# The causal mask of the transposed attention scores, moved from GpSimd to TensorE, with new orders of work

**Profiler page.** One profiled execution on the slowest core, in us unless ns is written; L12 is line 12 of the kernel. 1 busy time (PEld: TensorE's weight loads), 2 busy tenths in 40 slices (PEclk: granted clock), 3 DMA queues, 4 the chain that ended last, 5 costly groups with the idle time before them and its releaser, 6 DMA issues.

```text
span 793.4 us, 12779 instructions
## 1 busy us (share of the span) xinstructions
PE 612.6 (77%) x3776; PEld 359.0 (45%) x3781; DVE 621.0 (78%) x2537; ACT 369.5 (47%) x817; POOL 400.4 (50%) x555
## 2 busy tenths in 40 slices
PE   4484079829987799779977997799766986899884
PEld 2131034314444554455435554564344433656673
DVE  7489876996799599969998999799984999522532
ACT  3010026503662287237843784268522752586643
POOL 4010013502359645686569645874684436964543
PEclk9995558755899899899999999999997997999998
DMA  6212000031033000500151014200420102020030
GB/s 174 94 53 67 0 18 14 1 120 30 1 118 109 4 16 28 214 13 4 41 180 49 4 41 154 74 4 28 142 85 1 31 1 107 17 106 3 14 120 14
DMA packets 41626, 45.51 MB, mean 57 GB/s; under 512 B 4560, under 2 KB 39504, under 8 KB 39504
## 3 DMA queue, kind: packets, MB, share of 16 engines
q1 hardware_dynamic: 41552, 44.65, 17.0%
HBM read 23.14 MB, written 2.23 MB: 32 GB/s over the span
## 4 chain that ended last, share of the span: by engine, by line
PE 38%; DVE 35%; POOL 9%; issue 7%; ACT 5%; SPq 2%; DMA 1%; DVEq 1%; another core or an unknown queue 0%; ACTq 0%; POOLq 0%
DVE top L924 15%; PE y_ps L715 6%; PE s_ps L649 6%; PE t_ps L702 6%; POOL hid L589 3%; PE t_ps L772 3%; POOL hid L603 3%; DVE m_b L941 3%; DVE m_b L942 3%; PE s_ps L772 3%; ACT p_t L839 2%; DVE m_a L941 2%; PE s_ps L651 2%; PE s_ps L763 2%; PE s_ps L764 2%
## 5 line engine op out<-in xcount | busy, mean ns | idle before, releaser
L924 DVE MAX8 top<-s_ps 128x8 f32<-128x64 f32 (+4 forms) x1920 | 311.7, 238 | 57.2 <-PE s_ps L651 55.5
L839 ACT ACTIVATE p_t<-t_ps 128x512 f32<-128x512 f32 x307 | 173.2, 597 | 72.9 <-PE t_ps L702 68.1
L649 PE MATMUL s_ps<-k_st,q_st 72*128 72x128 bf16 (+3 forms) x512 | 158.3, 342 | 28.5 <-DVE top L924 13.7
L560 POOL TENSOR_SCALAR_AFFINE_SELECT p_t<-p_t 128x512 f32<-128x512 f32 x128 | 96.7, 776 | 102.4 <-ACT p_t L839 102.4
L589 POOL TENSOR_TENSOR hid<-silu,lin 128x256 f32<-128x256 f32 x108 | 99.6, 924 | 59.9 <-ACT lin L868 58.6
L702 PE MATMUL t_ps<-q_st,k_st 75*128 75x512 bf16 (+2 forms) x491 | 117.7, 317 | 14.5 <-ACT p_t L839 8.7
L603 POOL TENSOR_TENSOR hid<-hid,gate 128x256 f32<-128x256 f32 x128 | 108.6, 849 | 36.4 <-DVE hid L1106 28.8
L651 PE MATMUL s_ps<-mask_q,ident 128*128 128x128 bf16 x512 | 118.7, 243 | 0.0
L715 PE MATMUL y_ps<-p_t,v_pad 128*32 128x512 f32 (+3 forms) x1024 | 96.8, 478 | 15.4 <-POOL p_t L560 15.4
L649 PEld LDWEIGHTS s_ps<-k_st,q_st 72*128 72x128 bf16 x512 | 53.4, 105 | 95.4 <-DVE top L924 63.6
L772 PE MATMUL t_ps<-hid,wd 128*128 128x256 f32 x180 | 62.4, 430 | 34.4 <-POOL hid L603 31.7
(11 more groups left out here) (146 smaller groups left out, 986.9 us busy)
## 6 DMA issues: line engine op xcount, KB each, us to landing
gate<-gates_t SPq DMA_DIRECT2D x16, 1024.0 KB, 5.5
q_st<-parts SPq DMA_DIRECT2D x72, 128.0 KB
k_st<-parts SPq DMA_DIRECT2D x72, 128.0 KB
x_in<-in_L_attn_x SPq DMA_DIRECT2D x8, 256.0 KB, 3.0
x_res<-in_L_attn_x SPq DMA_DIRECT2D x8, 256.0 KB, 3.1
out<-f_summed SPq DMA_DIRECT2D x8, 256.0 KB, 2.2
wu<-in_L_ffn_w SPq DMA_DIRECT2D x1, 512.0 KB, 5.8
wv<-in_L_ffn_w SPq DMA_DIRECT2D x1, 512.0 KB, 6.7
```

What stands on the lines that cost most here:

```text
L560: last = nc.gpsimd.affine_select(out=on_diagonal, in_=on_diagonal, compare_op=ALU.is_ge, fill=0.0, base=0, pattern=[[0, 4], [1, P]], chann ...
L649: nc.tensor.matmul(bank[:, 0:w], q_st[p][0:KROWS, h * T + qt * P:h * T + qt * P + P], k_st[p][0:KROWS, h * T:h * T + w], start=True, stop= ...
L839: nc.scalar.activation(dst, src, ACT.Relu).then_inc(p_ready, 1)
L924: last = nc.vector.max(top[:, r, k, :], s_ps[(b.n * ROWSETS + r) % SBANKS][:, k:w:count])
```

**Timings so far.**

| | value |
|---|---|
| time, median of 3 runs | 796.9 us (796.86 to 799.75) |
| the profiled execution | 795.3 us |
| its span in the trace | 793.4 us |
| TensorE (PE) busy | 612.6 us, 77% |
| VectorE (DVE) busy | 621.0 us, 78% |
| ScalarE (ACT) busy | 369.5 us, 47% |
| GpSimd (POOL) busy | 400.4 us, 50% |
| chain that ended last, by engine | PE 38%, DVE 35%, POOL 9%, issue 7%, ACT 5% |
| largest lines of that chain | DVE top L924 15%, PE y_ps L715 6%, PE s_ps L649 6%, PE t_ps L702 6% |

**Task.**

```python
def sparsemax_lastdim(z):
    ...                                   # tau: the threshold of each row
    return jnp.maximum(z - tau, 0.0)
...
att = jnp.einsum('bhqd,bhkd->bhqk', q, k) * (1.0 / math.sqrt(hd))
causal = jnp.tril(jnp.ones((T, T), dtype=bool))
att = jnp.where(causal[None, None], att, -jnp.inf)
att = sparsemax_lastdim(att)
y = jnp.einsum('bhqk,bhkd->bhqd', att, v)
...
x = _layernorm(x + _L0_attn_ref(x, ...), axis=-1)
x = _layernorm(x + _L0_ffn_ref(x, ...), axis=-1)
```

**Patch.** The GpSimd job `mask` and its semaphore are gone. In `transposed` each product is followed by a second matmul into the same bank, which adds -1e30 beyond the diagonal in its first 128 columns, ahead of the relu: 16 heads by 4 key tiles in 8 batches, 512 more matmuls. `times_v` waits for the relu itself. The strings with the orders of all steps are new.

```diff
-            def mask(b, g, blk):
-
-                pool.wait_ge(p_ready, JOBS * b.n + 10 * g + (4, 8, 10)[blk])
-                for kt in ((0,), (1, 3), (2,))[blk]:
-                    at = T - P if kt == 3 else 0
-                    on_diagonal = p_t[blk][:, :, at:at + P]
-                    last = nc.gpsimd.affine_select(out=on_diagonal, in_=on_diagonal, compare_op=ALU.is_ge,
-                                                   fill=0.0, base=0, pattern=[[0, 4], [1, P]],
-                                                   channel_multiplier=-1)
-                last.then_inc(p_masked, 1)
...
                 for j, kt in tiles:
                     h, w = 4 * j + g, T - kt * P
-                    last = nc.tensor.matmul(bank[:, col:col + w], k_st[p][0:KTAU, h * T + kt * P:h * T + kt * P + P],
-                                     q_st[p][0:KTAU, h * T + kt * P:h * T + T], start=True, stop=True)
+                    nc.tensor.matmul(bank[:, col:col + w], k_st[p][0:KTAU, h * T + kt * P:h * T + kt * P + P],
+                                     q_st[p][0:KTAU, h * T + kt * P:h * T + T], start=True, stop=False)
+
+                    last = nc.tensor.matmul(bank[:, col:col + P], mask_q[:, T - P:T], ident16[:],
+                                            start=False, stop=True)
                     col += w
                 last.then_inc(t_ready, 1)
 
             def times_v(b, g, blk):
-                pe.wait_ge(p_masked, 12 * b.n + 3 * g + blk + 1)
+                pe.wait_ge(p_ready, JOBS * b.n + 10 * g + (4, 8, 10)[blk])
...
 HEAD = """
     project_x:0 project_qk:0*2 project_v:0 second_parts:0 load_stacks:0 project_x:1 scores:0*3
-    project_qk:1 scores:0*15 project_qk:1 scores:0*19 project_v:1 scores:0*4 second_parts:1 scores:0*17
-    load_stacks:1 scores:0*6 sort:0
+    project_qk:1 scores:0*10 project_qk:1 scores:0*5 project_v:1 scores:0*17 second_parts:1 scores:0*4
+    load_stacks:1 scores:0*19
 """
...
 STEP = """
-    up*3 down*2 up*2 down*2 up down up*2 down up down up count_short down residual up flags down up
-    scores fix down up down scores up scores turn_tau scores down scores up scores down scores*2 up
...
-    scores transposed times_v route scores transposed scores*2 transposed*2 scores times_v mask
-    transposed*2 sort transposed*2 mask turn_gates transposed times_v mask times_v*2 copy_y load_stacks
-    project_y
+    up*3 down up down*2 up*2 down up scores down up down scores up down up count_short down*2 residual
+    up*2 down flags scale_x1 fix up scores*3 down up scores turn_tau scores down up scores down scores*2
...
+    transposed scores transposed scores times_v transposed times_v transposed*3 route transposed
+    turn_gates times_v transposed*2 times_v*2 load_stacks copy_y sort project_y
 """
```

More of the change, by code:

```diff
@@ L69 @@
     project_x:0 project_qk:0*2 project_v:0 second_parts:0 load_stacks:0 project_x:1 scores:0*3
-    project_qk:1 scores:0*15 project_qk:1 scores:0*19 project_v:1 scores:0*4 second_parts:1 scores:0*17
-    load_stacks:1 scores:0*6 sort:0
+    project_qk:1 scores:0*10 project_qk:1 scores:0*5 project_v:1 scores:0*17 second_parts:1 scores:0*4
+    load_stacks:1 scores:0*19
 """
 STEP_0 = """
-    count_short flags scores*3 fix turn_tau scores*7 pad_v scores*3 load_residual scores*3 transposed
-    scores*3 transposed scores transposed scores transposed scores*4 transposed*2 mask transposed scores
@@ L76 @@
[L76 to L80, removed]
@@ L81 @@
-    scores mask scores transposed scores times_v scores*2 transposed*2 second_parts scores mask
-    transposed scores*2 times_v scores*2 transposed mask transposed scores times_v transposed*2 sort
-    transposed times_v mask transposed*2 mask times_v*2 copy_y load_stacks project_y
+    scores:0*3 pad_v project_x scores:0*3 sort:0 scores count_short flags scores*2 fix turn_tau scores*6
+    project_qk scores*2 transposed load_residual scores*2 transposed*2 scores transposed*2 scores
+    transposed scores*2 times_v scores*2 transposed*2 scores transposed*2 scores*2 transposed scores*3
@@ new lines @@
+    bias_residual transposed*2 scores*4 times_v scores*2 transposed*2 scores transposed*2 scores
+    transposed times_v scores transposed*2 scores times_v scores*3 project_qk transposed scores*2
+    times_v scores*2 transposed scores*2 transposed times_v scores*2 transposed scores*2 transposed*2
+    scores transposed scores*3 transposed scores times_v scores*2 transposed project_v scores
+    transposed*2 scores*3 second_parts scores times_v scores*2 transposed scores*2 transposed*4
+    times_v*2 transposed*4 times_v*2 load_stacks sort copy_y project_y
@@ L84 @@
 """
 STEP_1 = """
[L86 to L95, removed]
@@ L96 @@
-    transposed*2 scores transposed scores transposed*2 route times_v transposed turn_gates mask
-    transposed mask transposed mask sort times_v*2 load_stacks times_v copy_y project_y
+    count_short residual scale_x1 scores*6 project_x flags scores*2 fix scores*3 turn_tau scores*3
+    turn_x1 scores*2 project_qk scores*3 transposed logits pad_v scores route scores*2 transposed route
+    transposed scores*2 softmax route transposed*2 scores*2 route transposed route scores*2 transposed*2
+    scores load_residual times_v transposed scores route times_v transposed route transposed scores*3
@@ new lines @@
+    transposed scores route*2 transposed scores route transposed*2 route scores*3 times_v transposed*2
+    times_v transposed*2 scores*3 transposed*2 scores transposed scores*2 transposed scores times_v
+    route scores transposed*2 route project_qk scores times_v transposed scores*2 project_v scores
+    transposed scores*2 times_v scores transposed route second_parts route scores*2 transposed scores*3
+    transposed*2 scores times_v scores bias_residual route scores transposed scores transposed times_v
@@ L98 @@
+    scores transposed route transposed scores transposed route transposed times_v transposed*3 times_v*2
+    route copy_y turn_gates project_y load_stacks sort
 """
 STEP = """
-    up*3 down*2 up*2 down*2 up down up*2 down up down up count_short down residual up flags down up
-    scores fix down up down scores up scores turn_tau scores down scores up scores down scores*2 up
-    scores*2 down up scores*3 down scores up scores down scores*2 transposed down scores pad_v scores*2
-    down scale_x1 scores copy_out transposed scores transposed turn_out sum_out transposed turn_x1
@@ L104 @@
[L104 to L108, removed]
@@ L109 @@
-    route mask route project_qk scores*2 transposed times_v transposed scores*2 transposed mask scores
-    route bias_residual times_v transposed*2 scores*3 transposed route project_v transposed scores
-    transposed route scores*4 mask times_v transposed mask route*2 scores*2 second_parts transposed
-    scores transposed times_v route scores transposed scores*2 transposed*2 scores times_v mask
-    transposed*2 sort transposed*2 mask turn_gates transposed times_v mask times_v*2 copy_y load_stacks
@@ L114 @@
-    project_y
+    up*3 down up down*2 up*2 down up scores down up down scores up down up count_short down*2 residual
+    up*2 down flags scale_x1 fix up scores*3 down up scores turn_tau scores down up scores down scores*2
+    down scores up*2 scores*3 down up scores*3 load_residual down transposed scores turn_x1 scores*2
+    down scores down logits scores copy_out route pad_v transposed scores transposed turn_out transposed
+    scores transposed scores transposed scores transposed scores transposed scores transposed route
@@ new lines @@
+    sum_out softmax route times_v transposed scores times_v transposed scores project_x scores
+    transposed scores route*2 scores transposed times_v transposed scores transposed scores*2 route
+    transposed scores transposed route scores times_v scores scale_out transposed route transposed route
+    scores*2 route project_qk scores route transposed scores transposed scores*2 times_v route scores
+    transposed scores*2 transposed route transposed scores project_qk route scores*2 transposed*2
@@ L115 @@
+    scores*2 times_v route*2 scores transposed scores transposed scores bias_residual transposed scores
+    project_v scores route*2 transposed scores*2 times_v second_parts scores transposed scores
+    transposed scores transposed scores times_v transposed times_v transposed*3 route transposed
+    turn_gates times_v transposed*2 times_v*2 load_stacks copy_y sort project_y
 """
 END = """
-    up:4*2 down:4 up:4 down:4 up:4*2 down:4*2 up:4 down:4 up:4*2 down:4 up:4 down:4 count_short:6 up:4
@@ L118 @@
[L118 to L148, removed]
@@ L149 @@
-    up:7 down:7 up:7 down:7 up:7 down:7 up:7 down:7 up:7 down:7 up:7 down:7 up:7 down:7 up:7 down:7*3
-    copy_out:7 turn_out:7 sum_out:7 scale_out:7
+    up:4*2 down:4 up:4 down:4 up:4*2 down:4 up:4 scores:7 down:4 up:4 scores:7 down:4 up:4 down:4
+    scores:7 down:4 up:4*2 count_short:6 down:4 up:4 down:4 up:4 down:4 up:4 down:4 residual:5 flags:6
```

(37 more changed lines are left out.)

**Estimate beforehand.** The prediction took the steady steps to be bound by VectorE, with TensorE close behind. It summed 797 - 10 (hop) - 7 (products and new orders) + 7 (matmuls) = 787 us, with a range of 770 to 806 us.

**After the run.** Run time went up by 0.68%.

The changed kernel took 802.4 us in the median of 12 runs, beside 797.1 us of the kernel before: ratio 1.0068, 95% interval 1.0046 to 1.0090, so slower by 5.4 us (3.7 to 7.2). The profiled execution took 802.3 us, its span is 800.1 us.

A forecast was written before the change was run, and what follows sets the result against it.

The forecast's parts named there:

- a forecast gain of 10 us: Whole kernel: from 797 us before the change to a predicted 787 us.
- the hop: GpSimd's mask between relu and `times_v`: of TensorE's 15.4 us idle there, 10 us were to come back.
- the products and the new orders: Experts' products sooner on a lighter GpSimd, plus the new job orders: 7 us more gain.
- the matmuls: 512 small mask matmuls added on TensorE, about 4 us per batch: 28 to 33 us in all, 7 us on the path.
- the last two batches: Where most of the 7 us on the path was to fall: VectorE busy only 26 of 73 us, TensorE leading.
- Still beside VectorE and not over it: Steady steps: with the added matmuls TensorE goes to some 74 us of a step of 81.
- can only close VectorE's holes: Steady steps: the change can only close VectorE's holes of 6 to 10 us per step and shorten stretches another engine leads.
- the forecast's sign: Whole kernel: faster by over 0.5%, given a chance of 0.60.
- The rival: TensorE's extra 4 us per batch delay VectorE's scores, half of 33 us shows, hop hidden: about 808 us; slower had 0.24.

**Why the prediction was wrong.**

Two things turned a forecast gain of 10 us into a loss of 5.4 us. The larger, and the main cause of the outcome, is the place of a few jobs in the new strings. Each steady step asks TensorE for the next batch's first scores before that batch's stacks have landed, and the experts' matmuls wait behind them: 47.7 us of idle time for those DMAs in the changed kernel, 12.7 us before. With only two scores of each steady step and three of batch 7 moved behind that landing, everything else of the change kept, the kernel took 781.0 us (ratio 0.9816), 20 us less than as changed and faster than before. The wait is not a matter of the added matmuls: with them left out it was still 48.2 us. The second is that the trade itself was mispriced: moving the mask with all orders kept lost 6.0 us.

The result can be split in parts by two runs between the two kernels, each part known to about 3 us. Moving the mask from GpSimd to TensorE, with all orders kept, cost 6.0 us (801.8 against 796.0 us). The new orders of the head and of the first two steps, put in alone on top of that, gave 10.2 us back (792.1 us). The new orders of the steady steps and of the end took 9.6 us again. The parts add up to the measured 5.4 us because each is the difference of neighbours in one row of kernels. In the forecast's terms, 10 us of gain from the hop, 7 us from the products and the new orders, and 7 us of loss for the matmuls were measured as a gain of 7.1 us for GpSimd's whole mask, a gain of 0.6 us for all new orders together, and a loss of 13.1 us. So the mispriced trade alone already accounts for the miss of 15.4 us in the sum, and the 20 us of the misplaced scores are why the new orders didn't make up for it.

- **The GpSimd hop and its engine time.** The forecast had 10 us from the wait ahead of the product with v and 7 us from lighter products and new orders. The wait did go, from 15.4 to 1.0 us. But all that GpSimd's mask cost in time, its hop and its work together, was 7.1 us (4.8 to 9.5), measured by leaving out the mask altogether with the old orders. The forecast had taken two thirds of the idle time in front of a matmul as time of the kernel, and it wasn't all that.
- **The 512 matmuls.** The forecast had 28 to 33 us of TensorE work and 7 us of it on the path. TensorE's busy time differs by 17.6 us with and without them in the old orders, and the time by 13.1 us; in the new orders by 16.6 and 7.8 us. So the term was too small by 1 to 6 us. Nor did it fall mostly in the last two batches, as forecast: of the 8.7 us between the two profiled spans with the old orders none lies behind the seventh sort, of the 10.0 us with the new ones 6.5 us. With the old orders the trade was a loss: 13.1 us paid for 7.1 us. "Still beside VectorE and not over it" was true of the shares, TensorE 70 to 72 and VectorE 74 of 81.8 us, and yet not enough. A likely reading, not shown by a run, is that with both engines near 90% of a step the one is short of room in some stretches of it and the other in others, and each added piece shows in part.
- **The new orders: the step that failed with the largest effect.** The prediction gave them a share of 7 us of gain, on the argument that the change "can only close VectorE's holes". They gave 0.6 us. The prediction costed the operations and not the order, though the diff is mostly order.

  The steady step is in large part a ring: last product with v, the load of the stacks, first score, TensorE's work of the step in order. VectorE has little part in it: in one such step its search for the largest scores is 3.6% of the chain, and 13.7% in the step of before. But the ring is not TensorE's work alone, since leaving out 64 matmuls per step, some 3.8 us of TensorE (an estimate from 0.06 us each), shortened a step by only 1.3 us.

  One boundary of such steps shows where the slack went. In the kernel before, the first score came 25.4 us after the first issue of the load, and the DMA engines were done moving it at 421.4 us, 17.0 us after that issue, so some 8 us were to spare (the page gave a hint, a chain with SPq 2% and DMA 1%). In the changed kernel TensorE was there after 13.0 us, 12.4 us earlier. About 6.5 us of that are the five `up` and five `down` jobs that the new string takes from between the two, at 0.86 and 0.43 us each, which alone would not have used up the slack. Another 4.0 us are shorter waits for GpSimd's products of the experts, 2.7 and not 6.7 us in that stretch: a lighter GpSimd and fewer `down` jobs. And the load ended 2 us later, 19.0 us after its first issue, since it followed the gates' load more closely (by 0.9 and not 2.6 us). Together that is the 8 us to spare turned into a wait of 6.4 us.

  With the first scores later the change as a whole came out 14.7 us faster than the kernel before, so the forecast's sign hung on the place of two jobs in the steady step and three in the end. That 781.0 us lies close to the forecast 787 doesn't confirm its sum: two of its three terms were mis-sized.
- **The rival.** The forecast for the other side was that the added matmuls delay the scores that VectorE waits for, for 808 us. VectorE's wait for the scores did grow, from 55.5 to 68.4 us. Moving the mask with the old orders brought it to 62.1 us, so about half of the growth is the new orders'. In the new orders it was 64.6 us without the matmuls, and 47.8 us with them and the late first scores. So the matmuls are a part of it, and the place of the first scores weighs more. The rival's prices were the better ones: half of the 33 us reaching the end (13.1 us measured with the old orders), and a hop that was mostly hidden. But its 808 us, near the measured 802 us, leaves out the order, whose two halves happened to cancel (10.2 us of gain, 9.6 us of loss).

Why the new orders of the head and of the first two steps gain is only located (all ahead of the third sort), and not explained by a run. It is not the clock: with the same early orders the first 160 us had a granted clock of 0.99 to 1.00 in one trace and 0.76 to 0.81 in another, and the first three sorts came at the same times to 0.1 us (in a third trace with these early orders the first came 1.0 us sooner, so that much is scatter).

**What to carry to other kernels.**

When a diff rewrites the order in which in-order engines take their jobs, look for the rings that cross a step's boundary: when is the buffer free, when do its new contents land, and which engine asks for them first? An early request costs twice, since everything behind it waits as well. Two changes of one diff should be priced apart: here the trade of work was a loss of 6 us, half of the new orders a gain of 10 us, the other half a loss of 10 us that hid a gain of as much. An engine that a change unloads gives little where it wasn't last to finish, and 87 us less of work on GpSimd was worth 7 us here.

**What the runs showed of the hardware.**

- The 18 transfers of a stack load, 128 KB each, are issued one after the other in 0.61 to 1.2 us each, 13.6 us in all, and the last lands 6.4 us after its issue began. The data set the landing here: once the 2 MB of the gates were through at some 408 us, the DMA engines moved 182 to 194 GB/s in every microsecond until 421 us, with 49 to 55% of the 16 engines' time busy, 5 us beyond the last issue. Issues of 128 KB every 0.655 us would allow 200 GB/s (an estimate), so the queue is not far behind as a limit. Why the engines are busy only half the time wasn't looked into. The Trainium skill, "DMA: Bandwidth & Descriptors", section "Anatomy of one DMA — SWDGE (gpsimd) path", gives the sequencer's part as about 50 ns and a fixed cost of about 2 us. That is another path than this queue's, and the rows here, 0.61 us at the least, are over ten times its 50 ns. Loading the stacks ahead of the gates, on two queues or in fewer transfers wasn't tried.
- A small mask matmul (128 columns, bf16) took 0.05 to 0.06 us from its start to its successor's in the middle of a stream, at the higher clock level, as much as the forecast had. All 512 come to 26 to 31 us by that distance, yet TensorE's busy time rose by only 17 us with them. A likely reading, not tested, is that busy time contains the latency at the end of a group, which isn't added again.
- The granted clock was at 0.50 in the second half of a wait of 6.4 us and for over 2 us of work behind it. In the three steady steps the same matmuls kept TensorE busy 4.0 us longer with such waits (granted clock 0.94 to 0.96) than without them (0.98 to 1.00).
